# A deformable patch convolution: its first chunk by column tiles, later offsets between the sums, and the corner weights on VectorE

### What does this kernel compute?

```python
off = conv(x, offset_w, stride=16) + offset_b      # two offsets (y, x) for each of 256 pixels of a patch
py, px = base_y + off_y, base_x + off_x
sampled = sum over the four corners of (py, px) of pixel(corner) * wy * wx
y = einsum('bhwkc,ock->bohw', sampled, dconv_w)    # 192 channels for each of 32 images x 6 x 6 patches
h = gelu(batch_norm(y)); h = concat(h, txt)
h = h + attention(layernorm(h)); h = h + experts(layernorm(h))
```

### What was edited?

In the first chunk the offsets, hats and taps go by column tile: 27 steps of a third of a tap ahead of the 18 full ones of the two other chunks (`step(n)`), with nine small products in memory instead of three full ones. Only two tiles' offsets are made while the first loads arrive; the other seven tiles follow singly, between sums (`OFFSETS_BEHIND`), and VectorE takes them singly (`TAKEN_BEHIND`). The searches, the convolutions and the corner weighings have places in the same count of steps. The corner weights of the far offsets are computed by VectorE (`weigh_corners`) instead of GpSimd; `corner_weights` itself is the same ten operations. ScalarE makes the third chunk's magnitudes and hats ahead of copying out the first convolution; before, it made the magnitudes ahead of the first samples and the hats behind the first convolution. Four semaphores of the slots are merged into one.

```diff
@@ -45,9 +45,14 @@
 CORN = 4 * C
 ORDER = ((1, 1), (1, 0), (1, 2), (0, 1), (0, 0), (0, 2), (2, 1), (2, 0), (2, 2))
 HAT_AT = {("y", 1): 1, ("x", 1): 2, ("x", 0): 3, ("x", 2): 4, ("y", 0): 5, ("y", 2): 6}
-OFF_AT = (4, 6, 8)
-TAKE_AT = ((0, 6), (0, 8), (1, 2))
-FIND_AT = ((0, 5), (1, 3))
+SUBS = TAPS * HT
+STEPS = SUBS + TAPS * (HT - 1)
+OFFSETS_BEHIND = {4: (1, 0), 10: (1, 1), 16: (1, 2), 26: (2, 0), 29: (2, 1), 31: (2, 2)}
+TAKEN_BEHIND = {5: (0, 2), 10: (1, 0), 17: (1, 1), 25: (1, 2), 28: (2, 0), 32: (2, 1), 35: (2, 2)}
+BANK_FIRST = ((0, 6, 9, 12), (16,), ())
+FOUND_BEHIND = {8: 0, 26: 1, 35: 2}
+WEIGHED_BEHIND = {14: 0, 33: 1, 40: 2}
+CONV_BEHIND = {33: 0, 39: 1}
 EDGE = IMG + 1
 HALF_STEP, WHOLE_STEP = 8388607.5, 8388608.0
...
-        def hat_count(ck, i, j):
-
-            return ck * 2 * WIN + max(HAT_AT["y", i], HAT_AT["x", j])
+        def step(n):
+
+            if n < SUBS:
+                return (0, n // TAPS) + ORDER[n % TAPS]
+            return (1 + (n - SUBS) // TAPS, None) + ORDER[(n - SUBS) % TAPS]
+
+        def hat_count(ck, wt, i, j):
+
+            before = 2 * WIN * (wt if ck == 0 else HT - 1 + ck)
+            return before + max(HAT_AT["y", i], HAT_AT["x", j])
+
+        def products(n):
+
+            if n < SUBS:
+                return prod_v[:, n % (PRODS * HT) // HT, :, n % HT]
+            return prod_v[:, (n - SUBS) % PRODS]
+
+        def used_before(n):
+
+            if n < SUBS:
+                return n - PRODS * HT + 1
+            m = n - SUBS
+            return SUBS - HT * (PRODS - 1 - m) if m < PRODS else n - PRODS + 1
 
...
@@ -522,47 +572,51 @@
 
             for k in range(KC):
                 pe.wait_ge(ld_first[k], 32)
-                for wt in range(HT):
-                    last = nc.tensor.matmul(bank(wt), xc[:, 0, k, wt, :], woff[:, k, :], start=(k == 0), stop=(k == KC - 1))
+                for wt in range(2):
+                    last = nc.tensor.matmul(bank(7 - wt), xc[:, 0, k, wt, :], woff[:, k, :], start=(k == 0), stop=(k == KC - 1))
                     if k == KC - 1:
...
             last.then_inc(gram_done, 1)
+            for k in range(KC):
+                last = nc.tensor.matmul(bank(4), xc[:, 0, k, 2, :], woff[:, k, :], start=(k == 0), stop=(k == KC - 1))
+            last.then_inc(off_done, 1)
...
-            for wt in range(HT):
-                offsets(1, wt, (bank(3), bank(4), off_ps)[wt])
-
-            pe.wait_ge(off_taken, 2 * HT - 1)
-            for ck in range(HT):
-                for t in range(TAPS):
-                    n = TAPS * ck + t
-                    pe.wait_ge(prod_v_done, n + 1)
-                    by_channel = n + 1 if n == TAPS * HT - 1 else None
-                    transposed_sum(lambda c, wt, q: prod_v[:, n % PRODS, c, wt, q], ck, t == 0, each=by_channel).then_inc(prod_v_used, 1)
-                    if ck and t == 3:
-                        convolve(ck - 1)
-                    if ck == 0 and t in OFF_AT:
-                        wt = OFF_AT.index(t)
-                        pe.wait_ge(off_taken, 2 * HT + wt)
-                        offsets(2, wt, off_ps)
-                far_sum_of(ck)
+            for n in range(STEPS):
+                ck, wt = step(n)[0:2]
+                pe.wait_ge(prod_v_done, n + 1)
+                if n < SUBS:
+                    if n == TAPS:
+                        pe.wait_ge(off_taken, HT)
+                    transposed_sum(lambda c, w, q: products(n)[:, c, q], first=(n % TAPS == 0), only=wt).then_inc(prod_v_used, 1)
+                else:
+                    by_channel = n + 1 if n == STEPS - 1 else None
+                    transposed_sum(lambda c, w, q: products(n)[:, c, w, q], ck, (n - SUBS) % TAPS == 0, each=by_channel).then_inc(prod_v_used, 1)
+                if n in OFFSETS_BEHIND:
+                    at, w = OFFSETS_BEHIND[n]
+                    pe.wait_ge(off_taken, HT * at + w if at > 1 or w else 1)
+                    offsets(at, w, off_ps)
+                if n in CONV_BEHIND:
+                    convolve(CONV_BEHIND[n])
+                if n >= SUBS - 1 and (n + 1) % TAPS == 0:
+                    far_sum_of(ck)
             convolve(HT - 1)
 
 
-            pe.wait_ge(slot_nd, 1)
+            pe.wait_ge(slot_step, NORMED)
             for j in range(2):
...
@@ -821,9 +875,15 @@
                 nc.vector.tensor_tensor(off[:, ck, wt].rearrange("p q a -> p a q"), src.rearrange("p (a q) -> p a q", a=2),
                                         boff.rearrange("p (a q) -> p a q", a=2), ALU.add).then_inc(off_taken, 1)
 
+            def weigh_corners(ck):
+
+                ve.wait_ge(pixels_found, ck + 1)
+                corner_weights(nc.vector.tensor_tensor, nc.vector.tensor_scalar, then, far_gen[:, ck % 2], far_off[:, ck % 2].rearrange("p k a -> p a k"))
...
@@ -838,34 +898,38 @@
                 nc.vector.tensor_scalar(cell[:, 2], index, PATCH - 1, None, ALU.bitwise_and).then_inc(cells_found, 1)
 
             ve.wait_ge(ld_w, 32)
-            for wt in range(HT):
-                take_offsets(0, wt, bank(wt))
-            find_largest(0)
-            for ck in range(HT):
...
-                ve.wait_ge(ld_x[ck], 16)
-                for t in range(TAPS):
-                    i, j = ORDER[t]
-                    n = TAPS * ck + t
-                    ve.wait_ge(hats, hat_count(ck, i, j))
-                    if n:
-                        ve.wait_ge(prod_v_done, n)
+            for wt in range(2):
+                take_offsets(0, wt, bank(7 - wt))
+            for n in range(STEPS):
+                ck, wt, i, j = step(n)
+                if n in (0, SUBS, SUBS + TAPS):
+                    ve.wait_ge(ld_x[ck], 16)
+                ve.wait_ge(hats, hat_count(ck, wt, i, j))
+                if n:
+                    ve.wait_ge(prod_v_done, n)
+                if n < SUBS:
+                    weight = tap_w[:, wt]
+                    then(nc.vector.tensor_tensor(weight, haty[:, 0, i, wt], hatx[:, 0, j, wt], ALU.mult))
+                    if used_before(n) > 0:
+                        ve.wait_ge(prod_v_used, used_before(n))
+                    rows = weight.rearrange("p (r q) -> p r q", q=PATCH).unsqueeze(1).broadcast_to([128, C, PATCH, PATCH])
+                    nc.vector.tensor_tensor(products(n).rearrange("p c (r q) -> p c r q", q=PATCH), window(ck, i, j)[:, :, wt], rows, ALU.mult).then_inc(prod_v_done, 1)
+                else:
                     then(nc.vector.tensor_tensor(tap_w, haty[:, ck % 2, i], hatx[:, ck % 2, j], ALU.mult))
-                    if n >= PRODS:
-                        ve.wait_ge(prod_v_used, n - PRODS + 1)
-                    if n == TAPS * HT - 1:
+                    ve.wait_ge(prod_v_used, used_before(n))
+                    if n < STEPS - 1:
+                        nc.vector.tensor_tensor(pixels(products(n)), window(ck, i, j), bcast_c(tap_w), ALU.mult).then_inc(prod_v_done, 1)
+                    else:
                         for c in range(C):
                             weight = tap_w.rearrange("p w (r q) -> p w r q", q=PATCH)
-                            nc.vector.tensor_tensor(pixels(prod_v[:, n % PRODS])[:, c], window(ck, i, j)[:, c], weight, ALU.mult).then_inc(prod_v_done, 1)
-                        continue
-                    nc.vector.tensor_tensor(pixels(prod_v[:, n % PRODS]), window(ck, i, j), bcast_c(tap_w), ALU.mult).then_inc(prod_v_done, 1)
-                    if ck == 0 and t == 1:
-                        for wt in range(HT):
-                            take_offsets(1, wt, (bank(3), bank(4), off_ps)[wt])
-                    if (ck, t) in FIND_AT:
-                        find_largest(FIND_AT.index((ck, t)) + 1)
-                    if (ck, t) in TAKE_AT:
-                        take_offsets(2, TAKE_AT.index((ck, t)), off_ps)
-
+                            nc.vector.tensor_tensor(pixels(products(n))[:, c], window(ck, i, j)[:, c], weight, ALU.mult).then_inc(prod_v_done, 1)
+                if n in TAKEN_BEHIND:
+                    at, w = TAKEN_BEHIND[n]
+                    take_offsets(at, w, off_ps if at else bank(4))
+                if n in FOUND_BEHIND:
+                    find_largest(FOUND_BEHIND[n])
+                if n in WEIGHED_BEHIND:
+                    weigh_corners(WEIGHED_BEHIND[n])
 
             def affine(oc):
                 ve.wait_ge(bn_var, oc + 1)
...
@@ -1036,6 +1100,21 @@
                 then(nc.scalar.activation(dst, src, ACT.Abs, bias=-float(center)))
                 nc.scalar.activation(dst, dst, ACT.Relu, bias=1.0, scale=-1.0).then_inc(hats, 1)
 
+            def magnitudes_of(wt):
+
+                ac.wait_ge(off_taken, wt + 1)
+                for a in range(2):
+                    nc.scalar.activation(off_abs[:, a, wt], off[:, 0, wt, :, a], ACT.Abs).then_inc(abs_done, 1)
+
+            def hats_of(wt):
+                ac.wait_ge(abs_done, 2 * (wt + 1))
```

(100 more changed lines are left out.)

### Where does the old version spend its time?

One profiled execution on the slowest core, in us unless ns is written; L12 is line 12 of the kernel. 1 busy time (PEld: TensorE's weight loads), 2 busy tenths in 40 slices (PEclk: granted clock), 3 DMA queues, 4 the chain that ended last, 5 costly groups with the idle time before them and its releaser, 6 DMA issues.

```text
span 447.2 us, 9490 instructions
## 1 busy us (share of the span) xinstructions
PE 407.3 (91%) x3664; PEld 295.5 (66%) x3664; DVE 233.5 (52%) x480; ACT 161.4 (36%) x481; POOL 152.9 (34%) x319
## 2 busy tenths in 40 slices
PE   6999799699779999999999999989999999778794
PEld 2456556667758679999999999845554545334473
DVE  0167999599998366787777657202121211101244
ACT  1084600307201263576767667811212111111143
POOL 0027776677776033654545344200000000000024
PEclk9999999899999999999999999999999999988998
DMA  8992005753002349970502051799999999999987
GB/s 264 368 310 73 3 2 184 237 183 109 2 2 90 106 137 419 425 292 3 213 1 107 21 193 51 254 427 423 418 422 421 420 421 422 421 420 420 416 330 216
DMA packets 28560, 107.87 MB, mean 241 GB/s; under 512 B 4705, under 2 KB 16227, under 8 KB 19299
## 3 DMA queue, kind: packets, MB, share of 16 engines
q1 hardware_dynamic: 26787, 107.10, 61.5%
q0 software_dynamic: 1728, 0.16, 0.7%
HBM read 95.40 MB, written 11.85 MB: 240 GB/s over the span
## 4 chain that ended last, share of the span: by engine, by line
PE 63%; DVE 17%; DMA 12%; issue 4%; ACT 2%; SPq 1%; POOL 0%; POOLq 0%; DVEq 0%
DVE arena L860 10%; DMA arena<-weights 9%; PE psum L722 6%; PE psum L747 6%; PE psum L600 6%; PE psum L610 5%; PE psum L701 5%; DVE psum L852 4%; PE psum L526 4%; PE psum L495 4%; PE psum L518 4%; PE psum L481 4%; PE psum L621 3%; PE psum L630 2%; PE psum L649 2%
## 5 line engine op out<-in xcount | busy, mean ns | idle before, releaser
L495 PE MATMUL psum<-arena 128*128 128x128 f32 x540 | 63.7, 278 | 13.5 <-DVE arena L860 9.9
L495 PEld LDWEIGHTS psum<-arena 128*128 128x128 f32 x540 | 61.0, 149 | 18.5 <-DVE arena L860 11.8
L860 DVE TENSOR_TENSOR arena<-arena,psum 128x2304 f32<-128x2304 f32 x26 | 66.4, 2554 | 7.1 <-PE psum L495 6.3
L1424 POOL TENSOR_TENSOR arena<-arena 113x192 f32<-113x192 f32 x15 | 8.5, 589 | 150.5 <-ACT arena L1211 150.5
L1009 DVE COPY arena<-psum 128x192 f32<-128x192 f32 x16 | 5.7, 358 | 96.9 <-PE psum L747 96.9
L1199 ACT ACTIVATE arena<-psum 128x768 f32<-128x768 f32 x16 | 13.0, 812 | 112.1 <-PE psum L722 108.2
L722 PE MATMUL psum<-arena 128*32 128x384 f32 x512 | 49.5, 505 | 0.0
L701 PE MATMUL psum<-arena 128*32 128x384 f32 (+1 forms) x384 | 36.8, 454 | 10.0 <-issue 8.9
L747 PE MATMUL psum<-arena 128*32 128x192 f32 x768 | 36.1, 326 | 1.9 <-DMA arena<-weights 1.9
L722 PEld LDWEIGHTS psum<-arena 128*32 128x32 f32 x512 | 18.0, 114 | 25.6 <-issue 25.6
L747 PEld LDWEIGHTS psum<-arena 128*32 128x32 f32 x768 | 26.7, 110 | 8.9 <-issue 2.9
(11 more groups left out here) (161 smaller groups left out, 747.3 us busy)
## 6 DMA issues: line engine op xcount, KB each, us to landing
arena<-weights SPq DMA_DIRECT2D x63, 1152.0 KB, 20.0
far_d<-arena SPq DMA_DIRECT2D x3, 1152.0 KB, 8.5
arena<-far_d SPq DMA_DIRECT2D x3, 1152.0 KB, 5.1
arena<-x_halo SPq DMA_DIRECT2D x2, 1296.0 KB, 11.4
out<-arena SPq DMA_DIRECT2D x7, 336.0 KB
arena<-x_cols SPq DMA_DIRECT2D x2, 1152.0 KB, 7.4
off_d<-arena SPq DMA_DIRECT2D x3, 768.0 KB, 4.3
h_d<-arena SPq DMA_DIRECT2D x2, 1152.0 KB, 4.2
```

The lines of the kernel that those rows point to most:

```text
L495: last = nc.tensor.matmul(acc[:, 128 * n:128 * n + 128], piece(c, wt, slice(128 * half, 128 * half + 128)), ident, is_transpose=True, star ...
L860: nc.vector.tensor_tensor(pixels(prod_v[:, n % PRODS]), window(ck, i, j), bcast_c(tap_w), ALU.mult).then_inc(prod_v_done, 1)
```

### What were the times without the change?

| what | value |
|---|---|
| time, median of 3 | 450.24 us (449.35 to 452.02) |
| the profiled execution | 449.87 us, span 447.2 us, mean granted TensorE clock 0.984 |
| TensorE busy / VectorE / ScalarE / GpSimd | 91% / 52% / 36% / 34% |
| chain that ended last | TensorE 63%, VectorE 17%, DMA 12% |
| first search of the largest offsets (VectorE) | starts at 26.64 us |
| last product of a tap (VectorE) ends | near 146.6 us |
| last convolution (TensorE) ends | near 158.0 us |
| VectorE busy between 90 and 140 us | 47.43 of 50 us |

### Faster or slower?

The edit cost 3.3% of the run time.

The changed kernel takes 465.85 us (465.12 to 466.33, 4 runs) against 450.08 us of the kernel before in the same comparison: a ratio of 1.0332 (95% interval 1.0288 to 1.0376), 15.8 us slower. The forecast was slower, 459 us, with a range of 452 to 465 us, so the measured time lies just outside it. Every ratio here is worked out from the fast executions alone and need not equal the quotient of the medians beside it, which is 1.0350 in this comparison.

What follows compares the result with a forecast made beforehand. VectorE was taken to bound the kernel where the change acts and to roughly break even; a wait around the first convolution or late far samples would end the stage 7 to 11 us later, giving 459 us, range 452 to 465.

Steps and rivals of the forecast that it cites:

- An earlier start: First chunk, VectorE: products can begin near 19.5 us, when the image rows land, instead of 29.92; about -10 us.
- Small steps of 1.46 us: First chunk, VectorE: 27 small steps of about 1.46 us replace 9 of 3.66, adding 6.5 us.
- VectorE roughly breaks even: VectorE: earlier start and a lost 5.23 us wait roughly offset small steps, corner weighings, offset taking and a 3.3 us wait.
- TensorE stands about 8 us around the first convolution: TensorE waits about 8 us for last offsets and ScalarE; product before second convolution ends near 136.6 instead of 127.2 us.
- Far samples at 155 to 158 us: Third chunk, GpSimd: search ends near 116 us, some 39 us more to landed samples, at 155 to 158 instead of before 148.
- Either puts the stage's end 7 to 11 us later: End of the convolution stage: the first convolution's wait or the late far samples, each alone, delays it 7 to 11 us.
- The rest follows it: Kernel after the convolution stage: it shifts with the stage's later end, 7 to 11 us.
- The rival that the small steps bind the kernel: From the follow-up runs, not the prediction: VectorE's 27 small steps bind, 454 us or more in the final run; no chance given.

Runs made afterwards that it cites:

- the two main edits: Changed kernel with ScalarE copying out the first convolution's first half between the hats, and corner weights back on GpSimd: 457.86 us, ratio 1.0146.
- the last order: Changed kernel with ScalarE's copy between hats, corner weights on GpSimd, searches and second and third chunks' offsets earlier: 449.19 us, ratio 0.9948.

### Why was the prediction right in its direction and wrong in its size?

The main cause of the 15.8 us is the new order of the work, not the cut into column tiles. The change makes and takes the third chunk's offsets late, puts ScalarE's magnitudes and hats for them ahead of copying out the first convolution, and puts the corner weights on VectorE. With the first half of that convolution copied out after three of the six hats, and with the corner weights back on GpSimd, the changed kernel went from 3.3% above the kernel before to 1.5% above it. With the searches and the third chunk's offsets moved earlier as well it came to 449.2 us against 449.7 us of the kernel before, a ratio of 0.995, with every small step kept. The tiles are not free of cost: they add 8.3 us of VectorE's work against a start that is 8.8 us earlier, and 3.3 us of that start only move a search.

- **An earlier start, "about -10 us": smaller, and partly a mere move.** The first product started 8.8 us earlier (21.14 instead of 29.92 us): the image rows landed 11.6 us after their issue at 9.48 us, later than the estimate of 19.5 us. The forecast also booked as saved the 3.3 us of the first search, which only moved behind the first products.
- **Small steps of 1.46 us: a little low.** They took 1.52 us, so 27 of them 41.2 us against 32.9 us for 9 full ones, 8.3 us more instead of 6.5. The Trainium skill, VectorE: DVE Perf Modes, section on the TRN2 errata, says that many small tiles each pay a fixed latency that one large one pays once; this trace agrees, with 0.43 us for 256 columns where a third of the 0.97 us for 768 would be 0.32.
- **"VectorE roughly breaks even": this step failed.** By the first product of the third chunk VectorE was 5.3 us behind (121.53 against 116.20 us), where the forecast had about nothing. Its start was 8.8 us better and its waits 2.0 us shorter (5.7 against 7.7 us), but its work was 16.2 us longer: 8.3 us of small steps, 3.3 us of the moved search, 4.6 us of two corner weighings and 0.6 us of one more taking of offsets come to 16.8 us by their rows. Three terms of the forecast were short: the search was left out (3.3 us), the small steps were too cheap (1.8 us) and the start too early (1.2 us). Two waits for ScalarE's magnitudes, 0.47 and 1.76 us, weren't in it either, against a wait of 2.50 us of the kernel before that went. (The forecast counted two waits of VectorE for TensorE in the kernel before. There is a third of 1.04 us behind this point, which changes none of these sums.)
- **TensorE stands about 8 us around the first convolution: right, and its price right in part by luck.** It stood 2.38 and 6.18 us, 8.6 us together, and VectorE waited 9.44 us behind it; the forecast had this put the next convolution's product 9.4 us later. But the second half took 6.58 us instead of 4.2, at a granted clock of 0.63, which the forecast didn't have, and without which the wait would have been shorter. It also counted eight hat operations ahead of the copy where its rows hold ten, though its 8.3 us for them are right. The product ended at 141.9 us, not 136.6: these 5.3 us are the step above and not the wait. With ScalarE copying between the hats, the wait for it was 1.22 us, the half took 4.22 us, and the kernel 460.9 us.
- **Far samples at 155 to 158 us: missed.** The third search ended at 117.7 us, near the 116 forecast, but the samples came at 164.6 us. GpSimd had issued its last fetch of pixels by 138 us and then stood 9.76 us, until VectorE had made the corner weights behind step 40 of its 45. Without the weights the samples would have come near 156 us, by an estimate: of the 9.76 us it would have stood about 1.4 us for the pixels, as in the first chunk. The forecast took the weights out of GpSimd's chain and didn't put in the wait for whoever makes them now. With the weights on GpSimd the last far sum didn't wait, and the kernel took 461.9 us.
- **"Either puts the stage's end 7 to 11 us later": too small, by the step that failed above and by the "either".** The stage, up to the end of the last of the three convolutions, ended at 174.87 instead of 158.03 us, 16.8 us later. VectorE's 5.3 us, the 9.4 us wait behind the convolution and 1.3 us of waiting for far samples follow one another and add up to 16.0 us; the other 0.8 us are the last six sums, 12.9 us of TensorE's time instead of 12.0. The forecast took the first of these terms as zero and the two waits as alternatives.
- **"The rest follows it": right.** Behind the end of the stage the changed kernel ran for 288.8 us and the kernel before for 289.2 us.

The rival that the small steps bind the kernel was not excluded by the two main edits alone: with both the kernel still took 457.9 us, 1.5% more than before, where 451 us were expected. What was left was lateness too. In that run the first search came at 35.4 instead of 26.6 us, and GpSimd's chain through all three chunks stood for VectorE only once behind it, for 1.84 us. With the first search earlier the kernel took 455.6 us, and with the searches and offsets of the later chunks earlier too 449.2 us.

Open: what the early first search is worth alone, as the intervals of the ratios at 457.9 and 455.6 us overlap (those at 455.6 and 449.2 us don't). Not tried: the new order without the column tiles, which would show their cost alone, and other places for the corner weights in the last order, whose stage still ends on GpSimd's chain.

### What carries over to other kernels?

When work is cut finer so that an engine starts earlier, list everything that stood ahead of the old start: what is only moved behind it is not saved. Then follow each late product (here the last offsets) to every queue that it heads, since an engine that works in order passes its wait to unrelated work behind it, here from VectorE over ScalarE and TensorE back to VectorE. If operations are moved off a slow engine, the wait for the new maker goes into the slow engine's chain, from the place where they stand in the new maker's order.

### What did the runs show of the hardware that was not expected?

TensorE's clock fell in a wait of 6 us in the midst of dense work. The stretches below give start and end, length, the busy time of TensorE's matmuls, its weight loads, VectorE, ScalarE and GpSimd, then the granted clock, the DMA share and GB/s. They are of the changed kernel: the first half of the first convolution, the end of the wait, the second half and the end of that half. Then the same of the second half in the run where ScalarE copies between the hats:

```profile
113.02:117.20 4.18, 4.18 (x12) 1.83 (x12) 2.46 (x4) 4.06 (x6) 2.59 (x3) 1.00 0.49 189
122.00:123.39 1.39, 0.00 (x1) 0.00 (x1) 0.60 (x1) 1.30 (x3) 1.09 (x2) 0.50 0.77 294
123.39:129.97 6.58, 6.58 (x14) 3.17 (x15) 0.00 (x0) 0.00 (x0) 4.38 (x13) 0.63 0.04 3
128.50:129.97 1.47, 1.47 (x7) 0.77 (x6) 0.00 (x0) 0.00 (x0) 1.00 (x5) 1.00 0.00 0
```

```profile
120.22:124.40 4.18, 4.18 (x14) 2.13 (x15) 4.04 (x3) 4.08 (x6) 3.25 (x3) 1.00 0.73 243
```

Twelve matmuls of one shape take 4.18 us at a clock of 1.00 and 6.58 us at 0.63, which is a mean over parts at 1.2 GHz (0.50) and at 2.4 GHz (1.00): 2.4 us lost, and only after the wait. The Trainium skill, TensorE: Matmul & The Clock Gate, section "What's actually happening", says that the throttled state is the default and activity releases it; the trace agrees, as the clock was at 0.50 at the end of the wait and back at 1.00 before the half was over. With the wait at 1.22 us it stayed at 1.00. So a wait of TensorE was worth more than its own length here: 6.18 us of waiting cost 8.6 us. The kernel before shows it already: behind a wait of 3.60 us for ScalarE, 72 matmuls of 128x128 took 9.56 us (granted clock 0.83), and 8.11 us where no wait stood ahead of them.
